# Numerator sines taken from products of sines and cosines of q and k on PE

**Profile.** How to read it: one execution, slowest core, us unless ns; L and a number is a source line. 1 busy time by engine, 2 the same in 40 slices (tenths; PEclk the granted TensorE clock), 3 DMA queues, 4 the chain that set the end, 5 groups by cost and what they waited for, 6 DMA issues and landing times.

```text
span 1410.3 us, 17379 instructions
## 1 busy us (share of the span) xinstructions
PE 1089.1 (77%) x4820; PEld 518.9 (37%) x4820; DVE 1114.6 (79%) x1434; ACT 1110.2 (79%) x1691; POOL 1093.4 (78%) x862
## 2 busy tenths in 40 slices
PE   5577776777777777767776778677777899999998
PEld 3122322322232223223332323222222566666676
DVE  1899899889988998899889989998988465664343
ACT  2799898899889988998898999899888665553333
POOL 3499999999999899999999999999989755541000
PEclk9999999999999999999999999999999999999999
DMA  3300000000000000000000000000000000000000
GB/s 75 104 9 29 9 7 25 14 9 8 24 14 8 6 26 13 10 11 21 12 6 18 17 8 9 19 17 8 6 3 3 1 1 3 1 1 2 8 9 16
DMA packets 29078, 20.80 MB, mean 15 GB/s; under 512 B 6572, under 2 KB 25622, under 8 KB 28982
## 3 DMA queue, kind: packets, MB, share of 16 engines
q1 hardware_dynamic: 28364, 19.35, 4.9%
q10 hardware_dynamic: 618, 0.34, 0.1%
HBM read 12.33 MB, written 7.34 MB: 14 GB/s over the span
## 4 chain that ended last, share of the span: by engine, by line
PE 36%; POOL 20%; ACT 17%; issue 14%; DVE 10%; DMA 0%; ACTq 0%; SPq 0%; POOLq 0%; DVEq 0%
PE pair L1381 8%; POOL eight L441 6%; ACT pair L690 6%; DVE den L1014 5%; PE pair L1540 4%; PE pair L1528 4%; POOL eight L468 4%; DVE num L1007 4%; ACT den L677 4%; POOL head L441 3%; PE pair L1223 3%; PE pair L1393 3%; POOL eight L472 3%; PE pair L1353 2%; PE pair L1475 2%
## 5 line engine op out<-in xcount | busy, mean ns | idle before, releaser
L1381 PE MATMUL pair<-q_op,k_op 10*128 10x512 bf16 x2048 | 562.0, 604 | 274.7 <-DVE den L1014 115.2
L1014 DVE SCALAR_TENSOR_TENSOR den<-pair,den 128x1024 f32<-128x1024 f32 x384 | 457.0, 1217 | 57.4 <-PE pair L1381 54.9
L1007 DVE SCALAR_TENSOR_TENSOR num<-pair,num 128x1024 f32<-128x1024 f32 x384 | 454.2, 1216 | 48.5 <-ACT pair L690 44.3
L690 ACT ACTIVATE pair<-pair 128x1024 f32<-128x1024 f32 x384 | 384.7, 1013 | 34.7 <-PE pair L1381 32.1
L1381 PEld LDWEIGHTS pair<-q_op,k_op 10*128 10x128 bf16 x2048 | 102.4, 100 | 660.5 <-DVE den L1014 256.7
L441 POOL TENSOR_TENSOR eight<-den 128x1024 f32<-128x1024 f32 x64 | 150.9, 2358 | 48.7 <-DVE den L1014 48.7
L677 ACT ACTIVATE den<-pair 128x1024 f32<-128x1024 f32 x128 | 130.4, 1018 | 57.4 <-PE pair L1381 56.9
L441 POOL TENSOR_TENSOR head<-eight 128x512 f32<-128x512 f32 x128 | 163.9, 1280 | 10.0
L468 POOL TENSOR_TENSOR eight<-eight 128x1024 f32<-128x1024 f32 x64 | 153.6, 2400 | 5.0 <-ACT eight L696 5.0
L441 POOL TENSOR_TENSOR eight<-num 128x1024 f32<-128x1024 f32 x64 | 151.2, 2363 | 1.0 <-DVE num L1007 1.0
L472 POOL TENSOR_TENSOR eight<-eight 128x1024 f32<-128x1024 f32 x64 | 150.7, 2355 | 0.0
(11 more groups left out here) (209 smaller groups left out, 1499.4 us busy)
## 6 DMA issues: line engine op xcount, KB each, us to landing
k_op<-k_pieces SPq DMA_DIRECT2D x254, 12.0 KB
q_op<-q_pieces SPq DMA_DIRECT2D x252, 12.0 KB
q_pieces<-piece SPq DMA_DIRECT2D x48, 64.0 KB, 1.5
k_pieces<-piece SPq DMA_DIRECT2D x48, 64.0 KB, 1.6
xs<-in_x SPq DMA_DIRECT2D x16, 64.0 KB, 2.2
w_sb<-in_w SPq DMA_DIRECT2D x1, 1024.0 KB
out<-h SPq DMA_DIRECT2D x4, 256.0 KB, 2.3
q_op<-in_q_rows SPq DMA_DIRECT2D x16, 40.0 KB
```

The lines of the kernel that those rows point to most:

```text
L690: nc.scalar.activation(a[:, :], a[:, :], ACT.Sin).then_inc(act_done[c], 1)
L1007: nc.vector.scalar_tensor_tensor(n, pair[PAIR[c]][:, :], scale, n, ALU.mult, ALU.mult).then_inc(taken[c], 1)
L1014: nc.vector.scalar_tensor_tensor(d, pair[PAIR[c]][:, :], 1.0, d, ALU.mult, ALU.mult).then_inc(taken[c], 1)
L1381: mm = nc.tensor.matmul(a[:, t * 512:(t + 1) * 512], k_op[j][r:r + ROWS, lane, par * P:(par + 1) * P], q_op[j][r:r + ROWS, :, lane, :], st ...
```

**Timings so far.**

| what | us |
|---|---|
| median of 3 runs | 1414.41 (1413.29 to 1414.66) |
| the profiled execution's own time | 1412.12 |
| its span, first to last instruction | 1410.3 |
| busy in it: PE / DVE / ACT / POOL | 1089.1 / 1114.6 / 1110.2 / 1093.4 |
| granted TensorE clock | 1.000 throughout |

**Task.**

```python
diff = q[:, :, :, None, :] - k[:, :, None, :, :]          # 256 x 256 pairs x 16 dims
s = jnp.where(near0, R, jnp.sin(R * safe) / safe)         # safe = diff, 1 where diff is about 0
score = jnp.prod(s, axis=-1)
a4 = score ** 4
attn = a4 / (jnp.sum(a4, axis=-1, keepdims=True) + EPS)
out = jnp.einsum('bhqk,bhkd->bhqd', attn, v)
```

**Patch.**

- The numerator's chunks come from PE as finished sines: sin(q - k) = sin q cos k - cos q sin k, with sines and cosines of q and k in three bf16 pieces each. Six products of pieces (TERMS), twice, for each dim; a row tile has 25 rows in use, not 10. Matmuls in number and columns are as before.
- ACT's three sines a unit go, and n0's sine becomes a scaled copy. DVE multiplies nA, nB, nC straight from the fill.
- The order of fills, of DVE's multiplies, and the chunks' PSUM pairs (PAIR) are new; n0 is filled one unit earlier.
- The sine and cosine of q and k are taken per batch by ACT, in a PSUM bank; ACT rounds off the bf16 pieces, and DVE makes the remainders and third pieces with PSUM as a source (six instructions of 128 x 512 a batch, `leave` and `third_piece`). POOL's four such steps go. `reduce_args` now reads one operand from PSUM.
- `divide_o`'s two DVE multiplies become 16 small ACT instructions.
- Stores of pieces: 20 DMAs a batch, some writing a piece to two or three rows; loads: ten DMAs a head. The first head's sine operands are all loaded by SP.
- Side work of PE, ACT, DVE and POOL moves to other places; the convolution's four parts go to four places, one batch further ahead.

```diff
-PAIR = {"dB": 0, "nB": 0, "n0": 1, "dC": 1, "nC": 1, "d0": 2, "dA": 2, "nA": 2}
+PAIR = {"nB": 0, "nC": 0, "d0": 1, "dB": 1, "dC": 1, "n0": 2, "nA": 2, "dA": 2}
+TERMS = [(0, 0), (0, 1), (0, 2), (1, 0), (1, 1), (2, 0)]
+PLACES = [[[(0, 1, 3)], [(3, 1, 2)], [(5, 1, 1)]], [[(0, 3, 2), (5, 1, 1)], [(1, 3, 2)], [(2, 1, 1)]]]
+ROWS = [2 * NTERM + 1, KSIDE + NPIECE + 1]
...
             def store_piece(b, n, p):
+                sp.wait_ge(piece_made[n], 3 * b + p + 1)
...
+                for first, step, many in PLACES[n - 1][p]:
+                    for side in range(2):
+                        r = 2 * first + (n - 1 + side) % 2
+                        rows = (qs_dram, ks_dram)[side][r:r + 2 * step * (many - 1) + 1:2 * step, heads]
+                        sp.dma_start(rows.rearrange("r g (d t) -> (g d) r t", d=DH),
+                                     piece[n][p][:, side, :].unsqueeze(1).to_broadcast([P, many, L])).then_inc(piece_out[n], 16)
...
             def load_operands(i):
                 if i == 0:
                     load_k(0, 0, sp)
+                    load_q(0, 0, sp)
                     return
...
# POOL
-                    if step == 11:
-                        first_left(ahead, 1)
-                    if step == 13:
-                        third_piece(ahead, 1)
-                        first_left(ahead, 0)
-                    if step == 15:
-                        third_piece(ahead, 0)
...
# ACT
+            def sines(b):
+                nc.scalar.activation(block_ps(b, 1), arg.rearrange("p s t -> p (s t)"), ACT.Sin).then_inc(trig_made[0], 1)
+            def amounts(b):
+                nc.scalar.activation(arg, arg, ACT.Abs).then_inc(folded, 1)
+            def cosines(b):
+                nc.scalar.activation(o[:, 0:L], arg[:, 0, :], ACT.Sin, bias=right_col[:, 0:1])
+                nc.scalar.activation(o[:, L:2 * L], arg[:, 1, :], ACT.Sin, bias=right_col[:, 1:2], scale=-1.0).then_inc(trig_made[1], 1)
+            def take_piece(b, n, p):
+                nc.scalar.copy(piece[n][p][:, :, :].rearrange("p s t -> p (s t)"), block_ps(b, n)).then_inc(piece_made[n], 1)
+            def divide_o(b, u):
+                for g in range(H):
+                    mm = nc.scalar.activation(nrm["o"][:, u, g * DH:(g + 1) * DH], o_raw[:, b * H + g, u, 0:DH], ACT.Copy,
+                                              scale=o_rec[:, g, u:u + 1])
...
-                nc.scalar.activation(num[u // 2 % 2][:, u % 2, :], pair[PAIR["n0"]][:, :], ACT.Sin).then_inc(act_done["n0"], 1)
-
-            def sines(u, c):
-                nc.scalar.activation(a[:, :], a[:, :], ACT.Sin).then_inc(act_done[c], 1)
+                nc.scalar.activation(num[u // 2 % 2][:, u % 2, :], pair[PAIR["n0"]][:, :], ACT.Copy,
+                                     scale=LANE_SCALE).then_inc(act_done["n0"], 1)
...
# DVE
+            def leave(b, n):
+                nc.vector.scalar_tensor_tensor(a, a, 1.0, piece[n][0][:, :, :].rearrange("p s t -> p (s t)"),
+                                               ALU.mult, ALU.subtract).then_inc(left_made[n], 1)
+            def third_piece(b, n):
+                nc.vector.scalar_tensor_tensor(piece[n][2][:, :, :].rearrange("p s t -> p (s t)"), block_ps(b, n), 1.0,
+                                               piece[n][1][:, :, :].rearrange("p s t -> p (s t)"),
+                                               ALU.mult, ALU.subtract).then_inc(piece_made[n], 1)
...
                 if this:
                     times_den(u, "dB", taken["dA"])
                 side(u, 1)
+                if this:
+                    times_num(u, "nB", taken["nA"])
+                    times_den(u, "dC", taken["dB"])
+                side(u, 2)
+                if nxt:
+                    times_num(u + 1, "nA", act_done["n0"])
+                side(u, 3)
+                if this:
+                    times_num(u, "nC", taken["nB"])
                 if nxt:
                     times_den(u + 1, "dA", act_done["d0"])
-                if this:
-                    times_den(u, "dC", taken["dB"])
-                side(u, 2)
-                if this:
-                    times_num(u, "nB", taken["nA"])
-                side(u, 3)
-                if nxt:
-                    times_num(u + 1, "nA", act_done["n0"], LANE_SCALE)
-                if this:
-                    times_num(u, "nC", taken["nB"])
                 side(u, 4)
...
# PE
+                side(u, 1)
+                if this:
+                    fill(u, "dC", taken["dB"], u + 1)
+                if nxt:
+                    fill(u + 1, "nA", act_done["n0"], u + 2)
+                if this:
+                    fill(u, "nC", taken["nB"], u + 1)
                 if 0 <= u - 5 < 2 * NHEAD:
                     attend((u - 5) // 2, (u - 5) % 2)
+                if nxt:
+                    fill(u + 1, "d0", taken["dC"], u + 1)
+                side(u, 3)
+                if nxt:
+                    fill(u + 1, "dA", taken["nA"], u + 2)
+                    fill(u + 1, "dB", act_done["d0"], u + 2)
+                    fill(u + 1, "nB", taken["nC"], u + 1)
                 side(u, 2)
+                if 0 <= u + 2 < NUNIT:
+                    if u % 2 == 0:
+                        pe.wait_ge(op_in[(u + 2) // 2 % NOP], 160 * ((u + 2) // 2 // NOP + 1))
+                    fill(u + 2, "n0", taken["dA"], u + 2)
...
+            CONV = {(12, 2): (0, 0), (13, 2): (0, 1), (14, 1): (1, 0), (14, 2): (1, 1)}
```

More of the change, by code:

```diff
@@ L124, in build @@
         magic_col = sb("magic_col", [P, 2])
+        right_col = sb("right_col", [P, 2])
         prep = sb("prep", [P, 8, L])
[L126 to L129, removed]
+        arg = prep[:, 0:2, :]
+        turns = prep[:, 2:4, :]
+        piece = [[sb(f"piece{n}_{p}", [P, 2, L], BF16) for p in range(NPIECE)] for n in range(3)]
         k_op = [sb(f"k_op{i}", [P, 4, L], BF16) for i in range(NOP)]
@@ L296, in load_operands @@
                 for s in range(2):
[L297 to L303, removed]
+                    load_k(i, s, sp)
+                    load_q(i, s, sp)
             def load_expert(b):
@@ L334, in _ @@
             for b in range(B):
[L335 to L338, removed]
+                for p in range(NPIECE if b == 0 else 0):
+                    for n in range(3):
+                        store_piece(b, n, p)
+                for n in range(3 if b else 0):
+                    for p in range(NPIECE):
+                        store_piece(b, n, p)
+                for n in range(3):
+                    sp.wait_ge(piece_out[n], OUT_SIGNALS[n] * (b + 1))
                 for g in range(H):
@@ L418, in side @@
             def side(u):
[L419 to L422, removed]
-                    if step == 11:
-                        first_left(ahead, 1)
-                    if step == 13:
-                        third_piece(ahead, 1)
-                        first_left(ahead, 0)
-                    if step == 15:
-                        third_piece(ahead, 0)
[L430 to L433, removed]
+                p, r = u // UB, u % UB
+                if r == 1 and 0 < p + 1 < B:
+                    layer_scale("in", p + 1)
+                if r == 10 and 0 <= p - 1 < B:
+                    layer_scale("ffn", p - 1)
                 if u in (112, 124):
@@ new lines, in side @@
+                b = p + 1
+                if 0 < b < B:
+                    if at in ((2, 1), (2, 2)):
+                        normalise("in", b, place - 1)
+                    if at == (4, 1):
+                        keep_turned("in", b)
+                    if at == (5, 1):
+                        keep_args(b)
+                    if at == (5, 2):
+                        half_turns(b)
+                    if at == (5, 3):
+                        whole_turns(b)
+                    if at == (5, 4):
+                        take_piece(b, 0, 0)
+                    if at == (6, 3):
+                        take_piece(b, 0, 1)
+                    if at == (9, 2):
+                        sines(b)
+                    if at == (9, 3):
+                        take_piece(b, 1, 0)
+                    if at == (10, 1):
+                        take_piece(b, 1, 1)
+                    if at == (10, 2):
+                        amounts(b)
+                    if at == (10, 3):
+                        cosines(b)
+                    if at == (10, 4):
+                        take_piece(b, 2, 0)
+                    if at == (11, 1):
+                        take_piece(b, 2, 1)
@@ L957, in side @@
                         divide_o(behind, place - 2)
-                    if at in ((6, 1), (6, 2)):
-                        divide_o(behind, place + 1)
                     if at == (9, 1):
@@ L1256, in project_v @@
             def project_v(b):
-                pe.wait_ge(arg_made[1], b + 1)
+                pe.wait_ge(h_made, min(b + 2, B))
+                wait(pe, lg_made, b - 1)
                 for u in range(2):
```

437 lines of the change are left out of this document (224 added, 213 removed).

**Effect.** Faster: a run takes 2.4% less time than it did.

The changed kernel takes **1379.11 us** (median of four runs, 1376.73 to 1380.35) against 1413.85 for the kernel before beside it: ratio 0.9755, 95% interval 0.9735 to 0.9775. The forecast of 1377 was made against the profiled execution; that one took 1376.73, its span 1374.9.

What follows compares the result with a forecast made beforehand. No engine alone bounded the kernel: work and waits between engines did. Five steady batches -29.2, first two -8.3, last 15 units -6.5, start +9: -35 us from the profiled 1412.1 to 1377; range 1345 to 1406.

Steps and rivals of the forecast that it cites:

- Three sines a unit; order: Numerator chunks go from PE straight to DVE, and each fill fits the new order: a plain slot of 6.94 us.
- The splits and the fold: DVE's side work reading PSUM: six splits 3.8 us a batch in all, the fold (`reduce_args`) 0.7.
- The rival in which POOL's lock reaches the splits: Each of 42 DVE splits waits 2.05 us more for POOL: 86 us, time 1463; chance 0.03.
- The clip: DVE's clip of the folded angle in SBUF: taken as 1.2 us; up to 2.6 by the port-lock rule.
- The small instructions: Thirteen small instructions in DVE's side work, estimated at about 2.7 us a batch together.
- PE's side work: PE work of length s ahead of a fill makes DVE wait s - 0.93; near 7.3 us a batch with transposes.
- The sum of a batch: A steady batch is DVE's line of 119.4 us plus 7.3 of PE waits: 126.7, against 132.5 before.
- Moved to ACT: Sixteen divisions at about 0.19 us, 3 us in one slot, and sine, cosine and piece steps on ACT: costed at nothing.
- The floor of 121.2: POOL's need per batch without splits, hidden under DVE's line; rival with POOL as the bound: time 1343, chance 0.10.
- the waits were not kept: Rival: the same 15 us of waits stay, so a batch is 134.4 us and the time about 1436; chance 0.10.
- copies by ACT: Rival, nothing gained: ACT's copies of n0 and d0 pace the slots, batches near 131 us, time about 1410; chance 0.07.
- Start: Before the first fill: longer ACT chain, SP's stores and four more loads lose 9 us, ends 5 and 13.

Runs made afterwards that it cites:

- Experiments 1 and 3: 1: changed kernel with nA, nB, nC copied in place by ACT before DVE, 1457.27 us; 3: changed kernel with the old order of fills and multiplies, 1387.09 us.
- experiment 4: The changed kernel without the clip of the folded angle: 1361.64 us, ratio 0.965 to the kernel before.
- experiment 6: The changed kernel with each half of the convolution cut in three parts, not two, at six places of slots 12 to 15: 1358.61 us, ratio 0.9621.
- experiment 5: The changed kernel without the clip, and with ACT, not DVE, adding the small constant to the attention's row sums: 1355.95 us, ratio 0.9608.
- experiment 9: The changed kernel without clip, small add on ACT, convolution in six parts, first batch's stores and loads shared by two queues: 1341.4 us, ratio 0.9505.
- experiment 10: The kernel of experiment 9 with four unneeded POOL subtractions of 128x512 a batch: 1364.96 us, ratio 0.9668 to the kernel before the change.

**Why the prediction was right, and where it was not.**

*Three sines a unit; order.* Right. The hand-off of the earlier trace rows is all that a numerator chunk needs, no numerator multiply waits for ACT, and a plain slot is 7.02 for 6.94. Experiments 1 and 3 show the direct path as the cause.

*The splits and the fold.* Right: 0.68 to 0.69 alone where 0.72 stood, about 0.60 in a row for 0.64, which lies between the bounds of 0.5 and 1.2, nearer the narrow one. The rival in which POOL's lock reaches the splits is out.

*The clip.* Mis-sized. I took 1.2 between 0.41 and 2.62; it is 2.16. A whole POOL step, 2.6 with the clip's own time by the earlier trace rows, was nearer than my 1.2, and experiment 4 shows that none of the wait was covered. The Trainium skill, SBUF — State Buffer, "Who interferes with whom", has it that a `tensor_scalar` in a two-port mode and a GpSimd instruction exclude each other, and that whichever is issued first holds the shared ports for its whole length. The trace agrees: seven clips end 0.28 to 0.29 us behind POOL's step.

*The small instructions.* One of the thirteen was missed: the add of `divide_o`, which was 0.20 on average in the kernel before and is 1.12 at the median. The prediction priced small work by its size; this one is priced by where in POOL's step it falls. In the kernel before it began, in six of eight batches, 0.16 us ahead of a step of POOL, and so got through:

```profile
475.78 0.17 DVE L876 TENSOR_SCALAR o_den<-o_raw 128x16 f32<-128x16 f32 x1
...
475.94 2.36 POOL L441 TENSOR_TENSOR eight<-den 128x1024 f32<-128x1024 f32 x1 [0.70 <-DVE den L1014]
```

With the clip that is some 1.8 us a batch too little.

*PE's side work.* 7.3 us a batch was too much, and the excess lies outside the convolution. In the batch of units 48 to 64 DVE stands idle for 6.3 us: 1.5 are dB's hand-over, 3.8 lie around the convolution (slots 12 to 15, with a transpose and the gate), where 3.7 was forecast, and 1.0 elsewhere, where some 3.5 was forecast for output projections, expert and the rest. The two longest are:

```profile
533.91 2.56 DVE L1095 SCALAR_TENSOR_TENSOR den<-pair,den 128x1024 f32<-128x1024 f32 x2 [0.82 <-ACT den L735]
...
539.24 1.23 DVE L1095 SCALAR_TENSOR_TENSOR den<-pair,den 128x1024 f32<-128x1024 f32 x1 [1.63 <-PE pair L1466]
```

The first names ACT, but ACT's copy of d0 at 532.79 had itself waited 1.74 us for PE's fill. The rule of s - 0.93 is confirmed in size for the convolution by experiment 6, 2.3 for 2.7.

*The sum of a batch* came out partly by luck. Four of the five batches take 127.1 to 127.4 us; the fifth, with no convolution left to do, takes 123.6, and so the mean is 126.4. If each of DVE's instructions is counted from the end of the one before it, the 127.1 us of units 48 to 64 are 112.3 for the multiplies with dB's hand-over, where 111.0 was forecast; 9.9 of side work, where 8.4 was; and 4.8 of other waits, where 7.3 was. Misses of +1.3, +1.5 and -2.5 cancel.

*Moved to ACT.* The cost of nothing held to within 0.2 us a batch (experiment 5), though the divisions are 296 ns each, not 0.19; all sixteen in a row take 3.27 us, as they overlap, where 3 was forecast. I had the price of a copy without a per-partition operand. The Trainium skill, ScalarE: Activation LUTs, "What ACT_TABLE_LOAD costs", adds some 93 ns for a scale held in a column to 186 and 0.833 an element, which is 292 for 16 elements; the trace agrees.

*POOL.* It hides under DVE's line as forecast, at 93% busy. The floor of 121.2 is borne out: experiment 9 comes within 0.4 us of it, and in experiment 10 the floor with the added work is the batch.

*DMAs.* Nothing, as forecast: between 50 and 1045 us no idle time of an engine is put down to a DMA.

*The rivals.* At 126.4 a batch the waits were not kept (134.4) and copies by ACT set no pace (131); in the changed kernel POOL did not yet bind.

*Start.* Mechanism right, 44.5 for the first fill where 44.4 follows from +9. The rest of the +10.9 is the order: n0 is now filled and copied ahead of d0. In the changed kernel SP's queue bounds it:

```profile
24.81 0.37 SPq L308 DMA_DIRECT2D q_pieces<-piece  x1
25.23 0.43 SPq L310 DMA_DIRECT2D k_pieces<-piece  x1
27.25 0.38 SPq L318 DMA_DIRECT2D q_trig<-piece  x1
27.67 0.49 SPq L318 DMA_DIRECT2D k_trig<-piece  x1
29.68 0.36 SPq L318 DMA_DIRECT2D q_trig<-piece  x1
...
37.06 0.43 SPq L318 DMA_DIRECT2D k_trig<-piece  x1
...
38.77 1.43 SPq L253 DMA_DIRECT2D k_op<-k_trig  x2
40.25 1.64 SPq L265 DMA_DIRECT2D q_op<-q_trig  x4
```

From 29.68 to 37.49 sixteen stores take 7.8 us, one behind the other.

*The end.* The 3.3 us that the table shows are a matter of the mark. The last unit's last multiply, which comes first here for the kernel before and then for the changed one, now ends 7.5 us behind the unit's copy of d0, where it ended 13.7 us behind it:

```profile
1090.42 1.23 DVE L1007 SCALAR_TENSOR_TENSOR num<-pair,num 128x1024 f32<-128x1024 f32 x1 [0.27 <-ACT pair L690]
...
1052.18 1.20 DVE L1088 SCALAR_TENSOR_TENSOR num<-pair,num 128x1024 f32<-128x1024 f32 x1
```

From there to the end of the span it is 318.7 us before and 321.5 after: layer 1's stretch, taken as untouched, is 2.8 us longer, and why was not found. By these marks the first fill comes 9.1 us later, and from the first fill to the last multiply the kernel gained 47.4 us.

**What to carry to other kernels.**

Beside a POOL that is always busy, keep DVE's adds, clips and multiplies that work in SBUF alone off the path: in these runs they waited for the rest of POOL's step whatever their size, and an edit elsewhere moves where in that step they fall. Take an effect on such a wait out of a comparison before crediting the edit. And price a removed load twice, in the kernel at hand and in the one in which the next bound has been lifted: added work like POOL's splits cost 1.3 us a batch in one and 3.8 in the other.

**What had not been expected of the hardware.**

Not every small SBUF instruction waits: the reciprocal of 128x16 at 467.97 took 0.23 us in the middle of a POOL step, where the add of the same shape took 1.14 just before. And how long a store holds SP's queue did not follow what it writes: the first sine pieces go to three rows each (27.25 and 27.67) in 0.38 and 0.49 us, the first angle pieces to one row (24.81 and 25.23) in 0.37 and 0.43.
